# Token attention: order of VectorE's near adds, output division and projection split within a set

## The diff under test

In VectorE's program, the near adds of the set's scores are issued ahead of the division and ahead of the projection's split; they stood behind both. The other engines' programs, the instructions and the waits in front of each are the same.

```diff
                     for g in units_ahead(i):
                         maxima(g)
-                    if j == OUT and has_before(n, c):
-                        divide(*chunk_before(n, c))
-                    if m is not None and i in PROJ_SET:
-                        split_proj(m, b, PROJ_SET.index(i))
                     if weighs(n):
                         if i == 0:
                             dve.wait_ge(bs_in[a], 16 * (half(n) + 1))
                         for g in SETS[i]:
                             add_near(n, a, g)
+                    if j == OUT and has_before(n, c):
+                        divide(*chunk_before(n, c))
+                    if m is not None and i in PROJ_SET:
+                        split_proj(m, b, PROJ_SET.index(i))
                     maxima(unit_within(i))
```

## What the kernel has to compute

```python
q = shape(hidden_states @ wq)
k = shape(hidden_states @ wk)
v = shape(hidden_states @ wv)
scores = jnp.einsum('bhqd,bhkd->bhqk', q, k)
scores = scores + compute_bias(rel_bias, S, S)
attn = jax.nn.softmax(scores.astype(jnp.float32), axis=-1).astype(scores.dtype)
out = jnp.einsum('bhqk,bhkd->bhqd', attn, v)
...
return out @ wo
```

## Where the time went without the edit

| | |
|---|---|
| time, median of 3 | 3003.53 us (3000.48 to 3011.07) |
| profiled execution, its own time | 3005.31 us |
| its span | 3003.5 us |
| TensorE busy | 2730.6 us (91%) |
| VectorE busy | 1973.4 us (66%) |
| ScalarE busy | 1421.6 us (47%) |
| GpSimd busy | 273.5 us (9%) |
| mean granted TensorE clock | 0.950 of full speed |

### Its profile

How to read it: one execution, slowest core, us unless ns; L and a number is a source line. 1 busy time by engine, 2 the same in 40 slices (tenths; PEclk the granted TensorE clock), 3 DMA queues, 4 the chain that set the end, 5 groups by cost and what they waited for, 6 DMA issues and landing times. The chain is left out here.

```text
span 3003.5 us, 48858 instructions
## 1 busy us (share of the span) xinstructions
PE 2730.6 (91%) x15596; PEld 1756.3 (58%) x15596; DVE 1973.4 (66%) x3677; ACT 1421.6 (47%) x2181; POOL 273.5 (9%) x306
## 2 busy tenths in 40 slices
PE   5887878679999999999999999999999986999999
PEld 5777758435455455455555555455555455888887
DVE  4444351457677677677677677677677646788887
ACT  2262351424444445455455455454454444555555
POOL 1001010300000000000000000000000001212122
PEclk9978889769999999999999999999999986999999
DMA  3341330510010000000000000000000000000000
GB/s 121 88 61 37 74 57 5 175 67 3 12 14 3 12 13 3 12 13 3 12 13 3 12 13 3 12 14 3 12 12 1 1 1 1 5 7 3 7 3 8
DMA packets 111395, 69.15 MB, mean 23 GB/s; under 512 B 79896, under 2 KB 105048, under 8 KB 110208
## 3 DMA queue, kind: packets, MB, share of 16 engines
q1 hardware_dynamic: 108608, 55.30, 8.2%
q0 software_dynamic: 2304, 10.77, 2.2%
q10 hardware_dynamic: 288, 0.48, 0.0%
HBM read 45.16 MB, written 22.10 MB: 22 GB/s over the span
## 5 line engine op out<-in xcount | busy, mean ns | idle before, releaser
L1491 ACT ACTIVATE a_p<-a_s,a_bias_s 128x768 f32<-128x768 f32 (+1 forms) x912 | 743.4, 864 | 779.5 <-DVE a_s L1528 707.7
L1559 DVE TENSOR_REDUCE a_tm<-a_m 128x6 f32<-128x768 f32 x864 | 826.7, 957 | 184.6 <-PE a_m L1359 168.1
L1385 PE MATMUL a_o<-a_p,a_v 128*64 128x384 f32 x3456 | 664.9, 501 | 0.0
L1370 PE MATMUL a_s<-a_q_hh,a_k_hl 128*128 128x384 f32 x1728 | 436.6, 362 | 26.8 <-ACT a_p L1491 20.9
L1359 PE MATMUL a_m<-a_k_hl,a_q_hh 64*128 64x384 f32 x1728 | 349.9, 401 | 63.3 <-DVE a_tm L1559 40.8
L1370 PEld LDWEIGHTS a_s<-a_q_hh,a_k_hl 128*128 128x128 f32 x1728 | 285.9, 189 | 125.3 <-ACT a_p L1491 101.6
L1359 PEld LDWEIGHTS a_m<-a_k_hl,a_q_hh 64*128 64x128 f32 x1728 | 164.4, 186 | 331.6 <-DVE a_tm L1559 300.8
L1385 PEld LDWEIGHTS a_o<-a_p,a_v 128*64 128x64 f32 x3456 | 205.7, 136 | 251.2 <-issue 248.2
L1375 PE MATMUL a_s<-a_q_lm,a_k_hl 64*128 64x384 f32 x1728 | 281.6, 395 | 0.0
L1340 POOL TENSOR_TENSOR tok<-tok,a_ho 128x384 f32<-128x384 f32 x96 | 96.3, 1003 | 1759.0 <-DVE a_ho L1596 1759.0
L1528 DVE SCALAR_TENSOR_TENSOR a_s<-a_bias_s,a_s 128x155 f32<-128x155 f32 (+2 forms) x448 | 159.5, 359 | 117.8 <-PE a_s L1375 116.0
(11 more groups left out here) (234 smaller groups left out, 3803.8 us busy)
## 6 DMA issues: line engine op xcount, KB each, us to landing
n_k<-qk_store SPq DMA_DIRECT2D x36, 192.0 KB, 6.1
n_q<-qk_store POOLq DMA_DIRECT2D x36, 192.0 KB, 8.8
v_store<-v_sb SPq DMA_DIRECT2D x6, 1152.0 KB, 5.1
a_v<-v_store SPq DMA_DIRECT2D x16, 432.0 KB, 4.6
e_wf<-w SPq DMA_DIRECT2D x3, 1536.0 KB, 10.1
a_q_lm<-max_store SPq DMA_DIRECT2D x192, 1.5 KB
t<-x SPq DMA_DIRECT2D x2, 1152.0 KB, 7.5
qk_store<-c_k_hi SPq DMA_DIRECT2D x12, 192.0 KB, 1.9
```

The source lines that it names most:

```text
L1370: pe.matmul(s_ps[:, 2 * (g % 2) + k, 0:BAND], k_hl[a][:, tile(KEY_PAIRS[c][j][k])], q_hh[a][:, chunk(c)], start=True, stop=False)
L1385: mm = pe.matmul(o_ps[k * HALF:(k + 1) * HALF, 0, 0:BAND], vh[a][:, KEY_PAIRS[c][j][k], :], probs[:, 2 * ring(a, g) + k, :], start=(j == 0 ...
L1491: ins = act.activation(probs[:, 2 * ring(a, g) + first:2 * ring(a, g) + last, :], s_ps[:, 2 * (g % 2) + first:2 * (g % 2) + last, 0:BAND], ...
L1559: dve.tensor_reduce(to, m_ps[:, :, 0:BAND].rearrange("p b (t x) -> p b t x", x=TILE), AX.X, ALU.max).then_inc(s["max_read"], 1)
```

## Expected

The prediction took TensorE, waiting for VectorE's read of the maxima, to bound the attention. Division 62 us plus split 54 less 15 back made 101 us slower, so 3105 us, 8 times in 10 between 3055 and 3140 us.

## Timing with the edit

Run time went up by 2.7%.

The kernel became slower: 3083.71 us, median of 4 runs, against 3002.20 us of the kernel before beside it; ratio 1.0267 with a 95% interval of 1.0241 to 1.0292, so about 80 us (72 to 88). The profiled execution of the changed kernel took 3080.42 us, its span is 3078.6 us, 75.1 us over the span before.

The account below looks back on a forecast made before the run.

Parts of the forecast that it names:

- The bound: TensorE bounds the attention; VectorE's read of the maxima, its last work in a set, ends with nothing to spare.
- The division: In 96 sets (6 chunks, 16 image-heads), division behind the near add delays the maxima's read about 0.65 us: 62 us lost.
- The split: Projection's split behind the near add: 0.4 us lost in sets j = 1, 3 and 4, 135 sets, 54 us.
- The nothing that was taken for the sets j = 0: Split sets j = 0: no loss, since weighing one slot leaves room before the next maxima.
- What comes back: In some projection sets near adds and exponentials come up to 0.3 us earlier, so TensorE waits less: 15 us gained.
- The sum: The whole change: 62 + 54 - 15 = 101 us slower, so 3105 us.
- The other side: Near add holds ScalarE and TensorE in most sets, read has slack: about 2965 us; faster by over 0.3% given 0.05.

## Looking back

### Why the prediction held in direction, and where its sum was off

**The main cause.** TensorE has one buffer for the maxima and can't go on before VectorE has read it. The swap put a VectorE instruction that waits for TensorE's scores (the near add) ahead of work that was ready, or nearly so, and that used to fill that time (the division, the split); this work then ran after the scores and pushed the read back. TensorE's idle time until that read went from 40.8 to 117.8 us, 77.0 us, in a span that grew by 75.1 us. With the division put behind the near adds but also behind the read, that idle time was 40.6 us and the kernel took 3016.74 us, against 3055.40 us with the division between near add and read, and 3005.72 us before.

VectorE here worked in program order: in the division set of the changed kernel's trace that was looked at, the reciprocal's input, written by the output matmuls, was complete at 1483.93 us, and VectorE's work before was done at 1484.49. It then sat idle for 0.56 us, until the near add at 1485.04, and the reciprocal started only behind that, at 1485.21. The Trainium skill, "PSUM — Partial Sum Buffer", section "Engine vs sequencer instructions", says that VectorE's queue is strictly first in, first out; the trace agrees, with these 0.56 us of idle time ahead of ready work.

**The bound: right in kind, not in every set.** The prediction said that the read of the maxima, the last VectorE work of a set, ends with nothing to spare, from a weight load that starts 0.05 us after it. That holds in the set that it looked at, where the read and TensorE both moved by 0.48 us, and in the division sets of the chunks c0 and c1. In those of c2 to c5 the read ended 0.30 us ahead of the load. One of c5, before:

```profile
1428.03 0.62 PE L1375 MATMUL a_s<-a_q_lm,a_k_hl 64*128 64x384 f32 x4
...
1428.94 0.95 DVE L1559 TENSOR_REDUCE a_tm<-a_m 128x6 f32<-128x768 f32 x1
...
1430.20 0.19 PEld L1359 LDWEIGHTS a_m<-a_k_hl,a_q_hh 64*128 64x128 f32 x2 [0.60 <-DVE a_tm L1559]
```

and after:

```profile
1465.23 0.62 PE L1375 MATMUL a_s<-a_q_lm,a_k_hl 64*128 64x384 f32 x4
...
1466.95 0.95 DVE L1559 TENSOR_REDUCE a_tm<-a_m 128x6 f32<-128x768 f32 x1
...
1467.95 0.18 PEld L1359 LDWEIGHTS a_m<-a_k_hl,a_q_hh 64*128 64x128 f32 x2 [1.15 <-DVE a_tm L1559]
```

Before, the read ends at 1429.89 and the load starts at 1430.20, although the row puts its wait down to the read: TensorE was still weighing values, from 1428.76 to 1430.27. After, these are 1467.90 and 1467.95. Counted from the second score matmuls (line 1375), the read starts 0.81 us later and the load 0.55 us.

The Trainium skill, "Perfetto Trace Analysis", section "Optimization Strategy", says that the same gap repeated on the engine that should be saturated can mean that there is too little SBUF or PSUM for the next tile, with the buffer count as one cause. The changed kernel's trace fits that: in the two division sets looked at the maxima's matmuls are idle for 0.55 and 0.48 us, and the load ahead of them starts 0.05 us after the read of the one buffer ends; no run here had a second one.

**The division: about right, by two errors that partly cancel.** Forecast were 0.65 us in each of 96 sets, 62 us. The sets grew by 50.3 us in all, 0.53 us each, and with the division alone moved the kernel took 51 us more (46 to 57). By medians the read moved by 0.60 and 0.64 us in c0 and c1 and by 0.80 in c2 to c5, more than forecast; but in c2 to c5 some 0.25 us of it went into the 0.30 us that the read had to spare, which the sum left out. The 0.65 came near the result in part by luck.

**The split: the term that was mis-sized.** The prediction took 0.4 us for the sets j = 1, 3 and 4, 135 of them, 54 us. Their mean was 1.62 / 9 = 0.18 us, and with the split alone moved the kernel took 25 us more (20 to 30). Only two sets of nine came to about 0.4 us. Three things made the difference, by the medians. First, the read moved by 0.30 us in the mean and not by 0.4: in one such set VectorE had been idle already, 0.28 us for ScalarE, and exchanged that for 0.48 us for the scores, so the read moved by 0.21 us; and the last set of chunk 5 has no near add, so there nothing moved. Second, in three sets the read had 0.13 to 0.37 us to spare, as in the division sets: in c5 j3 (chunk 5, set 3) it moved by 0.40 us and the set grew by 0.08. Third, in two sets the earlier near add gave time back, as follows. The nothing that was taken for the sets j = 0 held: they grew by 0.03 us at most.

**What comes back: there, but half the size and out of sight.** The prediction gave 15 us for earlier exponentials; about 7 us came. With the split behind it, the near add of the sets j = 0 in c3 and c4 came 0.18 and 0.27 us earlier, and in the sets behind them (j = 1) TensorE needed 0.18 and 0.27 us less from the first score matmul to the second score matmuls: 1.07 became 0.89 us and 1.16 became 0.89. One set c4 j1, before:

```profile
1403.53 1.22 PE L1370 MATMUL a_s<-a_q_hh,a_k_hl 128*128 128x384 f32 x4
...
1404.13 0.30 PEld L1370 LDWEIGHTS a_s<-a_q_hh,a_k_hl 128*128 128x128 f32 x2 [0.42 <-ACT a_p L1491]
...
1404.68 0.62 PE L1375 MATMUL a_s<-a_q_lm,a_k_hl 64*128 64x384 f32 x4
```

and after:

```profile
1439.32 0.96 PE L1370 MATMUL a_s<-a_q_hh,a_k_hl 128*128 128x384 f32 x4
...
1439.66 0.30 PEld L1370 LDWEIGHTS a_s<-a_q_hh,a_k_hl 128*128 128x128 f32 x2 [0.15 <-ACT a_p L1491]
...
1440.21 0.61 PE L1375 MATMUL a_s<-a_q_lm,a_k_hl 64*128 64x384 f32 x4
```

That is 0.45 us an image-head, 7 us for 15. It does not show in the lengths of these sets, since their later part grew by 0.34 us each. With the split alone moved the two stretches shrank to 0.89 us as well, and with the division alone moved they stayed at 1.08 and 1.16. With VectorE made to wait for the scores ahead of division and split, and the near add still behind both, they grew to 1.34 us, and the kernel took 3139.58 us.

**The sum.** 62 + 54 - 15 = 101 us were forecast and 80 us measured (72 to 88). In the trace it was about 50 us for the division, 32 for the split before anything came back, and 7 back, 75 in a span that grew by 75.1. Most of the difference is the split less what came back, 39 us forecast and 25 measured; the rest is the division's.

**The other side.** A time of 2965 us was given for the case in which the near add holds TensorE in most sets and the read has slack. Part of both was there, and both were too small: earlier near adds gave back time in two kinds of set, 7 us where some 39 were needed, and the read's slack of 0.30 us in four of six division sets was less than the 0.80 us by which it moved.

### What to carry to other kernels

Before an instruction is moved ahead on an engine that works in order, look at what it waits for: if its input comes later than that of the work it passes, the engine idles, and the work that filled the wait is exposed behind it. Price it at the last instruction of the stretch that another engine waits for, here the read of a single buffer, and not at the instruction moved. For each piece of passed work subtract the wait that it had itself, and the time that this last instruction has to spare, read in every kind of set and not in one; of 0.76 us of division some 0.53 us came through, of 0.55 us of split 0.18 us.

### What was not expected

An added wait with nothing reordered cost more than the change: 134 us against 80. The near adds came later than they had, and the score matmuls' wait for exponentials doubled from 20.9 to 43.2 us, 22 us of the difference; the rest was not taken apart.

The division moved behind the read of the maxima, where it ends latest, cost only 11 us. The buffer that it frees was wanted soon in half of the chunks alone, where a projection follows; there the projection's weight loads waited for it 13.0 us in 1500 us.
